# Side jobs of an attention kernel on new units: sigmoid exps later, the spare bank held longer, two blocks projected in thirds

**Profiler page.** One profiled execution on the slowest core, in us unless ns is written; L12 is line 12 of the kernel. 1 busy time (PEld: TensorE's weight loads), 2 busy tenths in 40 slices (PEclk: granted clock), 3 DMA queues, 4 the chain that ended last, 5 costly groups with the idle time before them and its releaser, 6 DMA issues. The chain is left out here.

```text
span 1482.6 us, 26917 instructions
## 1 busy us (share of the span) xinstructions
PE 1267.4 (85%) x10031; PEld 560.9 (38%) x10032; DVE 682.6 (46%) x1524; ACT 1178.8 (80%) x1400; POOL 201.9 (14%) x249
## 2 busy tenths in 40 slices
PE   4558988989899999889998999998887558999897
PEld 2223322322333223233332333322222457888554
DVE  4636365245322532675345432322111397666376
ACT  2369999999999999999999999999998112888210
POOL 2300001001000010001001000000000002555475
PEclk9769999999999999999999999999999676999999
DMA  5563224226303221143234212230200281555454
GB/s 147 154 182 106 84 60 128 58 58 157 72 15 72 60 83 30 57 144 100 75 83 129 71 38 70 66 72 29 58 1 1 81 308 52 159 156 154 107 154 131
DMA packets 77312, 139.52 MB, mean 94 GB/s; under 512 B 22848, under 2 KB 46928, under 8 KB 75024
## 3 DMA queue, kind: packets, MB, share of 16 engines
q1 hardware_dynamic: 57568, 95.28, 23.2%
q0 software_dynamic: 14944, 41.65, 10.0%
q10 hardware_dynamic: 4688, 1.06, 0.3%
HBM read 98.08 MB, written 39.85 MB: 93 GB/s over the span
## 5 line engine op out<-in xcount | busy, mean ns | idle before, releaser
L690 ACT ACTIVATE a_probs<-psum 128x1024 f32<-128x1024 f32 x1088 | 1019.0, 1051 | 32.2 <-PE psum L973 20.6
L998 PE MATMUL psum<-a_probs,V 128*32 128x512 f32 (+3 forms) x5120 | 583.0, 541 | 13.2 <-DVE a_outT L737 6.3
L973 PE MATMUL psum<-q_rows,k_rows 32*128 32x512 f32 (+3 forms) x2560 | 277.7, 448 | 81.8 <-ACT a_probs L690 73.0
L731 DVE TENSOR_TENSOR a_probs<-a_probs,a_cap 128x1024 f32<-128x1024 f32 (+1 forms) x160 | 161.5, 1012 | 357.0 <-ACT a_probs L690 356.6
L973 PEld LDWEIGHTS psum<-q_rows,k_rows 32*128 32x128 f32 x2560 | 116.3, 184 | 369.9 <-ACT a_probs L690 297.7
L998 PEld LDWEIGHTS psum<-a_probs,V 128*32 128x32 f32 x5120 | 112.2, 109 | 169.3 <-issue 127.4
L1423 ACT COPY work<-W 128x770 f32 x80 | 66.7, 834 | 59.7 <-DVEq L1452 41.5
L645 POOL DMA_DIRECT2D q_parts<-p_outq x40 | 21.1, 534 | 596.9 <-DVEq L871 596.9
L1413 POOL DMA_INDIRECT work<-xn_rows,token x80 | 75.7, 946 | 122.2 <-POOLq L1120 69.2
L1507 PE MATMUL psum<-e_xsT,work 128*128 128x128 f32 x640 | 88.9, 283 | 0.4
L1507 PEld LDWEIGHTS psum<-e_xsT,work 128*128 128x128 f32 x640 | 79.0, 195 | 6.1 <-issue 3.6
(11 more groups left out here) (181 smaller groups left out, 1093.1 us busy)
## 6 DMA issues: line engine op xcount, KB each, us to landing
q_rows<-q_parts SPq DMA_DIRECT2D x256, 64.0 KB, 2.7
k_rows<-k_parts SPq DMA_DIRECT2D x64, 256.0 KB, 5.2
q_parts<-p_outq POOLq DMA_DIRECT2D x56, 256.0 KB, 4.0
k_rows<-k_parts SPq DMA_DIRECT2D x64, 192.0 KB, 3.8
sorted_y<-work SPq DMA_DIRECT2D x80, 128.0 KB
k_rows<-k_parts SPq DMA_DIRECT2D x64, 128.0 KB, 2.4
W<-experts SPq DMA_DIRECT2D x1, 6930.0 KB, 26.0
X<-x SPq DMA_DIRECT2D x8, 512.0 KB, 11.6
```

What stands on the lines that cost most here:

```text
L690: nc.scalar.activation(probs[:, u % P_BUFS], psum[:, s * 2:s * 2 + 2, :], ACT.Exp, scale=SCALE).then_inc(exp_rdy, 1)
L731: done = nc.vector.tensor_tensor(squares, squares, cap[:, None, None, :].to_broadcast([P, REP, len(pieces), P]), ALU.min)
L973: done = nc.tensor.matmul(out[:, at_:at_ + BLK - lo], k_rows[TILE_ROWS[head], i * P:(i + 1) * P], q_rows[TILE_ROWS[head], lo:BLK], start=( ...
L998: done = nc.tensor.matmul(psum[head * VC:(head + 1) * VC, ACC, lo:BLK], V4[:, b * QT + i, k, V_AT[h]:V_AT[h] + VC], probs[:, u % P_BUFS, h ...
```

**Timings so far.**

- time, median of 3 runs: 1485.62 us (1482.72 to 1489.61)
- profiled execution, its own time: 1484.4 us
- its span: 1482.6 us
- mean granted TensorE clock: 0.951
- TensorE matmul busy: 1267.4 us (85%)
- ScalarE busy: 1178.8 us (80%)
- VectorE busy: 682.6 us (46%)
- exps of the scores (L690): 1019.0 us busy, 1088 instructions

**Computes.**

```python
h = layernorm(x)
q, k, v = heads(h @ Wq.T), heads(h @ Wk.T), heads(h @ Wv.T)
v = v * sigmoid(heads(h @ Wg.T))
q, k = rotary(rms_norm(q)) * q_gain, rotary(rms_norm(k))
a1 = causal_softmax(q1 @ k1.T / sqrt(8)) @ v1        # first halves
a2 = causal_softmax(q2 @ k2.T / sqrt(8)) @ v2        # second halves
x = x + concat([a1 - lam * a2, a1 + lam * a2]) @ Wo.T
x = x + moe(layernorm(x))     # 16 experts, top 2 of them, and 2 shared ones
```

**Patch.** The sigmoid's exp of a block is issued in the third unit behind the copy of its last tile, where it was in the first; the work on V that needs it is put at least one unit behind it. Where a spare bank is copied out in a diagonal unit, the bank is kept from its next user for one unit more. For blocks 3 and 4, each tile is projected by six matmuls in six units (160, 144 and 144 columns, by two chunks of the features) in place of four of 224 columns. The order in which jobs are laid changes: the output of block 0 comes ahead of the projection of block 4, and the projection of block 5 ahead of the second output.

```diff
-BESIDE = [("projection", 3), ("projection", 4), ("output", 0), ("output", 1), ("projection", 5), ("projection", 6),
+BESIDE = [("projection", 3), ("output", 0), ("projection", 4), ("projection", 5), ("output", 1), ("projection", 6),
           ("output", 2), ("projection", 7), ("output", 3), ("output", 4), ("output", 5), ("output", 6),
           ("output", 7)]
...
-        COLS2, HALVES, Y_BUFS = COLS // 2, BT // 2, 3
+        HALVES, Y_BUFS = BT // 2, 3
+
+        def columns_of(i):
+
+            edges = (0, 160, 304, COLS) if i <= 4 else (0, COLS // 2, COLS)
+            return list(zip(edges, edges[1:]))
...
-            ROOM = 1.9
+            ROOM, hot = 1.9, set(diagonal)
...
                     end = t + pieces
                     while not fits(end, cost):
                         end += 1
-                    if not any(x in taken for x in range(t, end + 1)):
+                    free = end + 1 + (end in hot)
+                    if not any(x in taken for x in range(t, free)):
                         break
                     t += 1
-                taken.update(range(t, end + 1))
+                taken.update(range(t, free))
                 for x in range(pieces):
                     at[use + (x,)] = t + x
                 order[use] = t
-                return work(use + ("take",), end, cost)
+                return work(use + ("take",), end, cost) + (end in hot)
...
                 for tile in range(BT):
-                    t = bank(("qkvg", i, tile), t + 1, 4, 0.7)
-                at["sigmoid", i] = t
+                    t = bank(("qkvg", i, tile), t + 1, len(columns_of(i)) * DC, 0.7)
+                at["sigmoid", i] = t + 3
...
-                work(("v", i), t, 3.0)
+                work(("v", i), max(t, at["sigmoid", i] + 1), 3.0)
...
                     for x, i in enumerate(late):
-                        if t == at["sigmoid", i] + 1:
+                        if t == at["sigmoid", i]:
                             act.wait_ge(p_raw_rdy, (x + 1) * BT)
...
                 for k in range(BT):
-                    for h in range(2):
+                    for h, (lo, hi) in enumerate(columns_of(i)):
                         for c in range(DC):
                             if t == at["qkvg", i, k, h * DC + c]:
...
                                 done = nc.tensor.matmul(
-                                    psum[:, SPARE, h * COLS2:(h + 1) * COLS2], p_xnT[:, c, k * P:(k + 1) * P],
-                                    p_wt[:, c, h * COLS2:(h + 1) * COLS2], start=(h == 0 and c == 0),
-                                    stop=(c == DC - 1), skip_group_check=True)
-                                if h and c == DC - 1:
+                                    psum[:, SPARE, lo:hi], p_xnT[:, c, k * P:(k + 1) * P], p_wt[:, c, lo:hi],
+                                    start=(h == 0 and c == 0), stop=(c == DC - 1), skip_group_check=True)
+                                if hi == COLS and c == DC - 1:
                                     done.then_inc(spare_rdy, 1)
```

**Estimate beforehand.** ScalarE's exps were taken to set the pace in attention. Idle time won back (2 to 3 us) plus the later sigmoid (1 to 2) gave 3 to 5 us off 1485.6: 1482 us, range 1475 to 1488.

**Effect.** Change in run time: -0.89%.

| | before | after |
|---|---|---|
| time, median of 4 runs each | 1484.94 us (1482.72 to 1489.61) | 1472.44 us (1470.80 to 1473.79) |
| ratio | | 0.9911, 95% interval 0.9894 to 0.9928 |
| span of the profiled execution | 1482.6 us | 1469.4 us |
| mean granted clock | 0.951 | 0.948 |

A forecast was written before the change was run, and what follows sets the result against it.

The forecast's parts named there:

- What bounds the kernel: Where attention runs, ScalarE's 1088 exps (1019.0 us) set the pace; the change adds nothing to them and can only win idle time.
- The pool: ScalarE's idle time from 280 to 400 us above a quiet stretch, about 7.3 us, for thirds, job order and hold.
- quiet level: ScalarE's idle time in a quiet stretch such as 160 to 200 us, 0.64 us, subtracted from each of three stretches.
- The share of the pool: A third to a half of the 7.3 us idle time at 280 to 400 us expected back, 2 to 3 us.
- the longer hold: Longer hold of the spare bank, named among three things drawing on the 7.3 us at 280 to 400 us; no own size.
- The thirds: Beside attention, a 405 ns projection matmul becomes about two thirds of that per unit, over more units; part of the loss moves.
- The later sigmoid: At the sigmoid exps, two waits of 2.2 us in all could go; 1 to 2 us counted, since scores waits occur there.
- The risk named: Four moved jobs packed where TensorE is busy 35 to 39 of 40 us, each costing ScalarE 2 us: near 1492 us.

**Why the prediction was wrong.**

**The main cause.** The gain comes from the hold: where the spare bank is copied out in a diagonal unit, its next user comes one unit later. In the kernel before, VectorE copied a spare bank out behind the cut of a diagonal unit in seven places where TensorE wanted the bank in the next unit; the cut waits for the exps of its own unit, so the copy came late, TensorE stood for it, and ScalarE, which sets the pace, lost 0.94 to 1.48 us each time, 9.2 us together. With the hold alone added the kernel took 1471.1 us (ratio 0.9902), with the whole change 1472.4 (0.9911), and with the whole change less the hold 1483.1 (0.9972). With only the order of copy and cut turned round on VectorE, and every job left on its unit, the seven gaps fell from 9.2 us to 0.5 and the time to 1478.3 us (0.9959). That is 7.5 us, about half of the 14.8 that the hold alone gives against its own runs of the kernel before; the other half is not isolated by a run, since the hold also moves jobs to other units.

**The account of the 12.5 us**, from the gaps in front of ScalarE's exps in the two traces (a gap is the distance between the starts of two exps, less the 0.904 us at which they follow when nothing holds them): handovers behind diagonal copies -9.2 us; the five sigmoids -2.5 (4.04 to 1.55); units beside projection matmuls of blocks 3 and 4 -2.9 (4.84 to 1.92); the stretch in which TensorE was granted 1.2 GHz +3.8 (0.8 to 4.6); everything else -1.7, as the difference. The 3.8 us are not the clock's alone: that stretch opens with 1.95 us in which TensorE does nothing but wait for VectorE's copy of the attention result.

**What bounds the kernel** was right. ScalarE's exps set the pace, and the change adds nothing to them: they number 1088 in both, and the whole gain is in the time between them.

**The pool was sized wrongly, and this is the step that failed.** Thirds, the new order and the hold together were put at 2 to 3 us, as a third to a half of a pool of idle time; they gave about 10 us, the 12.5 less the 2.5 at the sigmoids. The prediction took the idle time of ScalarE in three stretches from 280 to 400 us, less a quiet level of 0.64 us each, as 7.3 us to draw from. The quiet level was no floor: the same quiet stretch has 0.02 us now. Four of the seven handovers lay outside, at 508, 712, 954 and 1011 us, and cost 5.5 of the 9.2 us. And idle time understates the loss, since exps that overlap start 0.904 us apart: the list shows 32.2 us of idle time, the starts 69.8 us.

**The share of the pool was wrong too.** A third to a half of it was expected back, with the thirds as the tool. In those stretches all but 0.12 of 9.2 us went. A gap of this kind goes nearly whole: with the copy ahead of the cut 0.5 of 9.2 us were left, and with the hold no such handover is left at all. The prediction named the longer hold and gave it no term of its own, though the diff says what it is for: a copy in a diagonal unit, which stands behind a 1.2 us cut.

**The thirds** (six smaller matmuls for each tile of blocks 3 and 4) did what was said of them, by less. Units beside the smaller matmuls (338 and 351 ns in place of 405) lose 0.04 us in place of 0.16, 2.9 us in all. But "about two thirds" of 405 ns would have been 270; a matmul of two thirds of the columns took 83 to 87% of the time. Undoing the thirds in the changed kernel costs 6.2 us, of which 3 are this loss and the rest are mostly gaps that the other plan has.

**The later sigmoid** was expected to give 1 to 2 us of its 2.2. Alone it gave 3.7 us (1482.2, ratio 0.9975), with an interval of 1.3 to 6.1 us, and the gaps at the sigmoids show 2.5. But 2.0 of these 2.5 us are the main cause again: block 4's sigmoid waited for a copy that stood behind a cut, and with the copy ahead of the cut its gap fell from 2.32 to 0.31 us with the sigmoid where it was. The wait is not replaced by one for scores, as had been feared.

**The risk named**, that moved jobs are packed over units where TensorE is busy, is real but small. Thirds and the new order were left out of the changed kernel and it took 1469.5 us (0.9895), no worse than with them. The gaps of the two traces sum to 57.3 us with them and 56.2 without. With them, units beside projection matmuls lose 3.0 us less. But three gaps behind the second layernorm (1.37, 1.38 and 1.18 us) stand where there is one of 1.39 without them, and the stretch at 1.2 GHz costs 4.6 us in place of 2.9. The kernel with only the thirds undone has the same three gaps (1.38, 1.40 and 1.19) and the same 4.6 us, so they go with the new order and not with the thirds. No run has the thirds without the new order.

**What to carry to other kernels.**

When side jobs run beside a loop, look at each place where one engine hands a shared buffer to another, and ask what stands ahead of that handover in the giver's queue. A job of half a microsecond behind one that waits for the current step comes a step late. Either let the next user come a step later, or put the short job first; both worked here. And where a pacing engine overlaps its instructions, measure its loss by the distance between starts over the whole phase, not by idle time in a few stretches.

**What the runs showed of the hardware.**

The exps take 1.05 us each and start 0.904 us apart when nothing holds them: in the kernel before, four in a row took 3.77 us from the first start to the last end.

VectorE worked its queue in order in both traces read for it: in the kernel before, a copy whose source was ready waited for the cut ahead of it and started at 288.79 us, as the cut's 1.22 us ran out, and it ran at 285.42 in the kernel in which it stood ahead. The Trainium skill, "TensorE: Matmul & The Clock Gate", section "Architectural detail: the array is 16× 32×32, not 1× 128×128", says the same of the queues of ScalarE and VectorE, while TensorE's may pull a weight load ahead. The trace agrees for VectorE.

TensorE's clock fell to 1.2 GHz once between 100 and 1130 us in each of the eight traces, for 3.4 to 13.7 us, and the place goes with the plan. It fell at 648.4 and 654.1 us in the changed kernel and the one with the thirds undone, behind the same wait of the same unit; at 508.1 and 507.4 with the hold alone and with hold and later sigmoid; at 374.1 and 373.4 with the later sigmoid alone and with copy and cut turned round. In six of the eight traces it fell at the longest time that TensorE stood still in this phase (1.56 to 2.72 us), from 0.5 us before its end to 2.0 us behind it. In the other two it fell 0.8 us behind a stand of 0.9 us, though others of up to 1.37 us were not followed by a fall, so the length of the stand alone does not decide it. The first row is the kernel with the hold undone, in the low stretch; the two in the second fence are the changed kernel, ahead of its fall and through it. The columns are: stretch, its length, busy time and count of TensorE's matmuls, of its weight loads, of VectorE, ScalarE and GpSimd, granted clock, DMA share, GB/s.

```profile
291.00:306.00 15.00, 14.96 (x76) 5.65 (x76) 1.50 (x5) 8.49 (x10) 0.00 (x0) 0.54 0.00 1
```

```profile
630.00:645.00 15.00, 12.49 (x156) 5.22 (x148) 10.79 (x19) 14.66 (x17) 0.00 (x0) 1.00 0.45 152
645.00:660.00 15.00, 11.84 (x84) 3.38 (x84) 8.13 (x22) 10.38 (x12) 0.00 (x0) 0.77 0.20 65
```

At the low clock TensorE is busy for 14.96 of 15 us and ScalarE for only 8.49, so TensorE is the one that bounds. In the changed kernel TensorE stood for 1.95 us until 648.87 for a copy of VectorE's. A lower mean clock also goes with a longer time between runs of one kernel: the kernel with the later sigmoid alone took 1480.4 to 1482.2 us in six runs with a mean clock of 0.951 or 0.952, 1482.9 in one with 0.949, and 1486.0 to 1487.9 in three with 0.945 to 0.947. Only one of these ten has a trace, so how much of the difference lies in attention is not known. What decides whether the clock falls, and for how long, was not tried, and it leaves about 3 us of the kernel with copy and cut turned round unsettled.
